# Products of the transposed probs with v for eight heads at a time

## The edit

The products with v take eight heads at a time, so they come twice a tile, at steps 0 and 8. Each matmul has 512 columns in place of 256, and the whole PSUM bank is filled. The ring of transposed heads grows from 4 to 8 slots, that of untransposed heads shrinks from 16 to 12, so that both together stay at 20. The copies of the result (ScalarE, VectorE) are twice as wide and half as many, and every semaphore count that goes by groups follows.

```diff
     SCALE, LN_EPS, L2_EPS = 8.0, 1e-5, 1e-12
     MASKED = -1.5e38
     LAG_T, LAG_V = 8, 9
-    TR, PR, SR = 16, 4, 3
+    GROUP = 8
+    TR, PR, SR = 12, 8, 3
 
 
 
@@ -382,10 +383,10 @@
                             need(pe, norm2_done[0], U + 1)
                         elif p == 0:
                             need(pe, null_pT_ready, O + 1)
-                        if p % 2 == 0:
-                            need(pe, oTl_ready, 4 * O + p // 2 + 1)
+                        if p % 4 == 0:
+                            need(pe, oTl_ready, 2 * O + p // 4 + 1)
                         last = three(m1[:], oT_h[:, p, :], oT_l[:, p, :], wo_h[:, p, :], wo_l[:, p, :], p == 0, False)
-                        if p % 2:
+                        if p % 4 == 3:
                             last.then_inc(oT_used, 1)
                         if p == PAIRS - 1:
                             need(pe, null_pT_ready, O + 1)
@@ -399,22 +400,22 @@
                     need(pe, scaled, tile_of(bb, jj) * PAIRS + hh // 2 + 1)
                     need(pe, pT_odd if hh % 2 else pT_even, tile_of(bb, jj) * PAIRS + hh // 2)
                     for k in range(jj + 1):
-                        last = nc.tensor.transpose(pT_bank[hh % 2][:, k * P:(k + 1) * P], probs[:, hh, k * P:(k + 1) * P], ident[:])
+                        last = nc.tensor.transpose(pT_bank[hh % 2][:, k * P:(k + 1) * P], probs[:, s % TR, k * P:(k + 1) * P], ident[:])
                     last.then_inc(pT_made, 1)
                 piece(b, j, h)
 
 
                 bb, jj, hh, there = head_at(b, j, h, LAG_V)
-                if there and hh % QUAD == QUAD - 1:
-                    T, g = tile_of(bb, jj), hh // QUAD
-                    need(pe, pT_even, T * PAIRS + 2 * g + 2)
-                    need(pe, pT_odd, T * PAIRS + 2 * g + 2)
+                if there and hh % GROUP == GROUP - 1:
+                    T, g = tile_of(bb, jj), hh // GROUP
+                    need(pe, pT_even, T * PAIRS + 4 * g + 4)
+                    need(pe, pT_odd, T * PAIRS + 4 * g + 4)
                     if g == 0:
                         need(pe, v_copied, T + 1)
-                    need(pe, oTl_ready, 4 * T + g)
+                    need(pe, oTl_ready, 2 * T + g)
                     for k in range(jj + 1):
                         for i in range(2):
-                            last = nc.tensor.matmul(o_bank[i * DH:(i + 1) * DH, 0:2 * P], v[:, k, :],
+                            last = nc.tensor.matmul(o_bank[i * DH:(i + 1) * DH, :], v[:, k, :],
                                                     probs[:, TR + i:TR + PR:2, k * P:(k + 1) * P],
                                                     start=(k == 0), stop=(k == jj))
                     last.then_inc(pv_made, 1)
@@ -484,7 +485,7 @@
                 if there and hh % 2 == 0:
                     T = tile_of(bb, jj)
                     need(act, pT_made, T * H + hh + 1)
-                    need(act, pv_made, T * 4 + hh // QUAD)
+                    need(act, pv_made, T * 2 + hh // GROUP)
                     n = (jj + 1) * P
                     nc.scalar.activation(probs[:, TR + hh % PR, 0:n], pT_bank[0][:, 0:n], ACT.Copy).then_inc(pT_even, 1)
                 up, (ub, uj) = real(b, j, 1), where(b, j, 1)
@@ -521,11 +522,11 @@
                         need(act, scores_made, (V - 1) * H + 4 * i + 4)
                         nc.scalar.activation(q_hh[:, 4 * i:4 * i + 4, :].rearrange("p c n -> p (c n)"), m0[:], ACT.Copy).then_inc(qTh_ready, 1)
                 ob, oj, hh, there = head_at(b, j, h, LAG_V)
-                if there and hh % QUAD == QUAD - 1:
-                    O, g = tile_of(ob, oj), hh // QUAD
-                    need(act, pv_made, 4 * O + g + 1)
-                    need(act, oT_used, 4 * (O - 1) + g + 1)
-                    nc.scalar.activation(oT_h[:, 2 * g:2 * g + 2, :].rearrange("p c n -> p (c n)"), o_bank[:, 0:2 * P], ACT.Copy).then_inc(oTh_ready, 1)
+                if there and hh % GROUP == GROUP - 1:
+                    O, g = tile_of(ob, oj), hh // GROUP
+                    need(act, pv_made, 2 * O + g + 1)
+                    need(act, oT_used, 2 * (O - 1) + g + 1)
+                    nc.scalar.activation(oT_h[:, 4 * g:4 * g + 4, :].rearrange("p c n -> p (c n)"), o_bank[:], ACT.Copy).then_inc(oTh_ready, 1)
                 if up and h == KT_AT:
                     hl, hm = new_keys(uj)
                     need(act, kT_made, U + 1)
@@ -545,7 +546,7 @@
                 if there:
                     T, n = tile_of(eb, ej), (ej + 1) * P
                     need(act, biased, T * H + e + 1)
-                    nc.scalar.activation(probs[:, e, 0:n], probs[:, e, 0:n], ACT.Exp, bias=neg_max[:, ej % 2, e:e + 1],
+                    nc.scalar.activation(probs[:, (T * H + e) % TR, 0:n], probs[:, (T * H + e) % TR, 0:n], ACT.Exp, bias=neg_max[:, ej % 2, e:e + 1],
                                          scale=-1.0, accum_out=sums[:, ej % 2, e:e + 1]).then_inc(exp_done, 1)
                     if e % QUAD == QUAD - 1:
                         q = slice(e - QUAD + 1, e + 1)
@@ -647,16 +648,16 @@
                         lo_half(nc.vector, q_l1[0:DH, 4 * i:4 * i + 4, :].rearrange("p c n -> p (c n)"), m0[0:DH, :],
                                 q_hh[0:DH, 4 * i:4 * i + 4, :].rearrange("p c n -> p (c n)")).then_inc(qTl_ready, 1)
                 ob, oj, hh, there = head_at(b, j, h, LAG_V + 1)
-                if there and hh % QUAD == QUAD - 1:
-                    O, g = tile_of(ob, oj), hh // QUAD
-                    need(dve, oTh_ready, 4 * O + g + 1)
-                    lo_half(nc.vector, oT_l[:, 2 * g:2 * g + 2, :].rearrange("p c n -> p (c n)"), o_bank[:, 0:2 * P],
-                            oT_h[:, 2 * g:2 * g + 2, :].rearrange("p c n -> p (c n)")).then_inc(oTl_ready, 1)
+                if there and hh % GROUP == GROUP - 1:
+                    O, g = tile_of(ob, oj), hh // GROUP
+                    need(dve, oTh_ready, 2 * O + g + 1)
+                    lo_half(nc.vector, oT_l[:, 4 * g:4 * g + 4, :].rearrange("p c n -> p (c n)"), o_bank[:],
+                            oT_h[:, 4 * g:4 * g + 4, :].rearrange("p c n -> p (c n)")).then_inc(oTl_ready, 1)
                 bb, jj, hh, there = head_at(b, j, h, LAG_T)
                 if there and hh % 2:
                     T = tile_of(bb, jj)
                     need(dve, pT_made, T * H + hh + 1)
-                    need(dve, pv_made, T * 4 + hh // QUAD)
+                    need(dve, pv_made, T * 2 + hh // GROUP)
                     n = (jj + 1) * P
                     nc.vector.tensor_copy(probs[:, TR + hh % PR, 0:n], pT_bank[1][:, 0:n]).then_inc(pT_odd, 1)
                 for half, bank in ((0, m1), (1, m0)):
@@ -732,8 +733,8 @@
                     if h == 0:
                         need(dve, neg_null_s_done, T + 1)
                     need(dve, scores_made, T * H + h + 1)
-                    need(dve, pT_made, (T - 1) * H + h + 1)
-                    nc.vector.tensor_tensor_reduce(out=probs[:, h, 0:n], in0=score_bank[(j * H + h) % SR][:, 0:n],
+                    need(dve, pT_made, T * H + h - TR + 1)
+                    nc.vector.tensor_tensor_reduce(out=probs[:, (T * H + h) % TR, 0:n], in0=score_bank[(j * H + h) % SR][:, 0:n],
                                                    in1=bias[:, h, S - n:S], scale=-1.0,
                                                    scalar=neg_null_s[:, j % 2, h:h + 1], op0=ALU.add, op1=ALU.min,
                                                    accum_out=neg_max[:, j % 2, h:h + 1]).then_inc(biased, 1)
@@ -801,7 +802,8 @@
                     nc.gpsimd.tensor_tensor(null_p[:, qj % 2, :, q], null_e[:, qj % 2, q].unsqueeze(1).to_broadcast([P, 3, QUAD]),
                                             rden[:, qj % 2, q].unsqueeze(1).to_broadcast([P, 3, QUAD]), ALU.mult).then_inc(null_p_done, 1)
                     for lo in (qh - 3, qh - 1):
-                        nc.gpsimd.tensor_tensor(probs[:, lo:lo + 2, 0:n], probs[:, lo:lo + 2, 0:n],
+                        at = (T * H + lo) % TR
+                        nc.gpsimd.tensor_tensor(probs[:, at:at + 2, 0:n], probs[:, at:at + 2, 0:n],
                                                 rden[:, qj % 2, lo:lo + 2].unsqueeze(2).to_broadcast([P, 2, n]), ALU.mult).then_inc(scaled, 1)
                 for i in range(4):
                     if h == NORM_AT[i] and real(b, j, NORM_TILE[i]):
@@ -818,7 +820,7 @@
                 if real(b, j) and h == (3 if j else 10):
                     T = tile_of(b, j)
                     if j == 0:
-                        need(pool, pv_made, T * 4)
+                        need(pool, pv_made, T * 2)
                     need(pool, kv_copied, T + 1)
                     nc.gpsimd.tensor_copy(v[:, j, :], kv[:, j % 2, DH:2 * DH]).then_inc(v_copied, 1)
                 if up and h == Q_DONE[1] + 2:
```

## What the kernel has to compute

```python
q = (xn @ Wq).reshape(b, n, HEADS, DIM_HEAD).transpose(0, 2, 1, 3)
k, v = (kv[..., :DIM_HEAD], kv[..., DIM_HEAD:])
...
sim = jnp.einsum('bhid,bjd->bhij', q, k) * SCALE
sim = sim + attn_bias
sim = jnp.where(causal, neg, sim)
attn = jax.nn.softmax(sim, axis=-1)
out = jnp.einsum('bhij,bjd->bhid', attn, v)
out = out.transpose(0, 2, 1, 3).reshape(b, n, HEADS * DIM_HEAD)
return ln(out @ Wout, g_out)
```

## Baseline

| | |
|---|---|
| time, median of 3 runs | 2231.18 us (2230.73 to 2231.86) |
| the profiled execution: time, span | 2227.9 us, 2226.1 us |
| TensorE matmul busy | 2044.3 us (92%) |
| TensorE weight load busy | 1569.7 us (71%) |
| VectorE busy | 1807.4 us (81%) |
| ScalarE busy | 1337.6 us (60%) |
| GpSimd busy | 1222.6 us (55%) |
| chain that ended last | TensorE 68%, VectorE 22%, issue 7% |
| granted TensorE clock, mean | 0.99 |

### One profiled run, no edit

The page is one execution under the profiler, slowest core; times in us unless marked ns, Lnnn a source line. Parts: engine busy times, 40 slices in busy tenths (PEclk is TensorE's granted clock), DMA queues, the critical chain, the costliest instruction groups (busy, mean ns, idle before and its releaser), DMA issues.

```text
span 2226.1 us, 42723 instructions
## 1 busy us (share of the span) xinstructions
PE 2044.3 (92%) x12600; PEld 1569.7 (71%) x12600; DVE 1807.4 (81%) x5399; ACT 1337.6 (60%) x4101; POOL 1222.6 (55%) x1552
## 2 busy tenths in 40 slices
PE   4589999999999999999999999999999999999997
PEld 1267777777777777777777777777777777777775
DVE  6478788888878888887888888788888888888885
ACT  2156566666656666665666666666665666666663
POOL 0055565565565556556555656556565655655553
PEclk9789999999999999999999999999999999999999
DMA  4200000000000000000000000000000000000000
GB/s 134 92 1 21 11 20 21 15 17 20 21 11 20 19 13 21 20 11 21 20 12 20 21 20 11 21 20 12 20 21 20 11 21 20 12 20 21 13 14 15
DMA packets 28419, 48.80 MB, mean 22 GB/s; under 512 B 4368, under 2 KB 6928, under 8 KB 28192
## 3 DMA queue, kind: packets, MB, share of 16 engines
q1 hardware_dynamic: 28192, 46.07, 6.6%
HBM read 29.24 MB, written 16.82 MB: 21 GB/s over the span
## 4 chain that ended last, share of the span: by engine, by line
PE 68%; DVE 22%; issue 7%; DMA 1%; POOL 1%; SPq 1%; ACT 1%; DVEq 0%; POOLq 0%; ACTq 0%
PE bank L324 11%; PE bank L326 11%; PE bank L325 11%; PE bank L417 10%; PE bank L402 8%; PE bank L435 6%; DVE probs L736 5%; PE bank L436 5%; DVE q_l L221 3%; PE bank L377 3%; DVE q_norm L701 2%; DVE y L728 2%; DVE probs L661 2%; DVE xT_l L221 2%; DVE o_st L721 2%
## 5 line engine op out<-in xcount | busy, mean ns | idle before, releaser
L548 ACT ACTIVATE probs<-probs,neg_max 128x512 f32<-128x512 f32 (+3 forms) x1024 | 575.9, 562 | 580.1 <-DVE neg_max L736 566.5
L736 DVE CUSTOM_DVE_ANT_0 probs<-bank,bias,neg_null_s 128x512 f32<-128x512 f32 (+3 forms) x1024 | 557.0, 544 | 282.7 <-PE bank L436 273.9
L804 POOL TENSOR_TENSOR probs<-probs,rden 128x1024 f32<-128x1024 f32 (+3 forms) x512 | 645.1, 1281 | 0.0
L402 PE MATMUL bank<-ident,probs 128*128 128x128 f32 x2560 | 455.9, 276 | 22.0 <-ACT probs L489 13.1
L801 POOL TENSOR_TENSOR null_p<-null_e,rden 128x12 f32<-128x12 f32 x256 | 53.5, 209 | 694.9 <-DVE rden L752 694.8
L402 PEld LDWEIGHTS bank<-ident,probs 128*128 128x128 f32 x2560 | 316.0, 141 | 91.1 <-issue 52.6
L417 PE MATMUL bank<-probs,v 128*64 128x256 f32 x2560 | 334.2, 390 | 23.2 <-issue 23.1
L489 ACT ACTIVATE probs<-bank 128x512 f32<-128x512 f32 (+3 forms) x512 | 217.1, 424 | 186.0 <-PE bank L417 184.9
L435 PE MATMUL bank<-k_hl,q_hh 128*128 128x256 f32 (+2 forms) x768 | 297.6, 388 | 0.0
L417 PEld LDWEIGHTS bank<-probs,v 128*64 128x64 f32 x2560 | 166.3, 136 | 144.6 <-issue 92.8
L436 PE MATMUL bank<-k_hm,q_l 128*128 128x256 f32 (+2 forms) x768 | 260.0, 339 | 0.0
(11 more groups left out here) (135 smaller groups left out, 3871.6 us busy)
## 6 DMA issues: line engine op xcount, KB each, us to landing
x_in<-in_x SPq DMA_DIRECT2D x64, 256.0 KB, 2.9
out<-y SPq DMA_DIRECT2D x64, 256.0 KB, 3.2
probs<-bias_table SPq DMA_DIRECT2D x4, 1024.0 KB, 10.1
probs<-in_L_cond_Wq SPq DMA_DIRECT2D x1, 2048.0 KB, 13.9
probs<-in_L_cond_Wout SPq DMA_DIRECT2D x1, 2048.0 KB, 14.9
bias<-in_L_cond_w SPq DMA_DIRECT2D x1, 1024.0 KB, 9.0
mask_u<-in_mask_BxS_bf SPq DMA_DIRECT2D x16, 64.0 KB, 3.3
bias<-in_L_cond_b SPq DMA_DIRECT2D x2, 256.0 KB, 6.6
```

What stands on the lines that cost most here:

```text
L402: last = nc.tensor.transpose(pT_bank[hh % 2][:, k * P:(k + 1) * P], probs[:, hh, k * P:(k + 1) * P], ident[:])
L548: nc.scalar.activation(probs[:, e, 0:n], probs[:, e, 0:n], ACT.Exp, bias=neg_max[:, ej % 2, e:e + 1], scale=-1.0, accum_out=sums[:, ej % 2 ...
L736: nc.vector.tensor_tensor_reduce(out=probs[:, h, 0:n], in0=score_bank[(j * H + h) % SR][:, 0:n], in1=bias[:, h, S - n:S], scale=-1.0, scal ...
L804: nc.gpsimd.tensor_tensor(probs[:, lo:lo + 2, 0:n], probs[:, lo:lo + 2, 0:n], rden[:, qj % 2, lo:lo + 2].unsqueeze(2).to_broadcast([P, 2, ...
```

## On the chip

About level: a run takes 0.3% less time than it did.

The changed kernel takes 2223.0 us in the median (2220.69 to 2227.07), against 2230.73 us for the kernel before on the same chip: a ratio of 0.997, with a 95% interval of 0.9958 to 0.9981. It is faster by 7.7 us where 20 were forecast, and the forecast range ended at 2185 and 2238.

A forecast was written before the change was run, and what follows sets the result against it. TensorE, busy 92% of the span, sets the pace, VectorE leading around tile borders. Savings of 30 us and 70 us leaving step 4, against 50 us at the border, leave 50, over half lost from step 12: 2211 us, 2185 to 2238.

The forecast's parts named there:

- A burst that vanishes saves its fixed part: TensorE's products with v: 128 of 256 bursts vanish, each saving 0.23 us, about 30 us of TensorE time.
- The columns of step 12 move to step 8, those of step 4 to step 0: Streamed columns: from 12 to 8 within the stretch TensorE leads; from 4 to 0, 1.1 us a tile, into the border.
- The border gets longer by about 0.8 us a tile: Tile border: late scores of head 0 and VectorE's doubled first subtraction of oT cost 0.8 us a tile, about 50 us.
- 70 us leave step 4: Step 4 of each tile: its burst goes into that at step 0, so 70 us leave step 4.
- Over half of what is left is lost to VectorE from step 12 on: From step 12 on: VectorE leads, its own work hardly shrinks, and over half of the 50 us left is lost.
- The other way round: Tile border, lengthened by step 0's doubled burst: full 1.1 us a tile lost, nothing regained, 2245 us; slower given 0.21.
- The smaller ring costs nothing: Ring of untransposed heads: costs nothing, as TensorE transposes head s-8 before the scores of head s; the ring needs s-12.

## Looking back

### Why the prediction missed the size

The forecast was 2211 us, 20 us less than before; the kernel came out 7.7 us faster, at 2223.0 us. The main cause: TensorE did its work faster, as foreseen, but gave most of the time back at step 5 of the 16 steps of a tile. There the query projection overwrites a PSUM bank out of which VectorE must first take null_pT, the transposed probs of the null key, and TensorE waits for that. The wait rose from 2.8 to 49.7 us. With y, VectorE's last operation on an output tile, moved from just ahead of null_pT to just behind it, and nothing else, the wait fell to 7.5 us and the kernel from 2223.0 to 2184.0 us; in the kernel before the same move took it from 2229.4 to 2222.7 us only. Below, a burst is the products with v of one group of heads, one after another on TensorE, and the border is the stretch from about step 14 of a tile to step 4 of the next, in which the prediction saw VectorE lead.

- *A burst that vanishes saves its fixed part, about 0.23 us, 30 us in all.* Right in kind, too small. The step without its burst (4) lost 1.44 us, the step that took the columns over (8) gained 1.06, so 0.38 us a burst and, with two a tile, about 49 us; TensorE's busy time fell by 38.2 us. The entry and the fixed part of the burst were counted, but not the slower start behind it: 0.34 us from the first score matmul to the second (1152.03 to 1152.37 us in the trace before) where neighbours are 0.23 us apart. With bursts of eight heads made of 256-column matmuls the kernel took 2223.9 us: the number of bursts pays, not the width.
- *The columns of step 12 move to step 8, those of step 4 to step 0.* Wrong way round. A product of eight heads waits for the eighth, so work can only go later: from 4 to 8, and from 12 to step 0 of the next tile. It was thus the columns of step 12, out of the stretch where TensorE leads, that went into the border.
- *The border gets longer by about 0.8 us a tile, from the late scores of head 0 and the wider subtraction of oT.* The size was right: TensorE's steps 0 to 3 went from 8.12 to 8.87 us, 0.75 us more. The wider subtraction is part of it: with the one of step 1 cut in two of 256 columns, and the second put at step 5, step 3 came back by 0.28 us.
- *70 us leave step 4.* This is the step that failed. 1.44 us a tile did leave step 4, some 92 us over 64 tiles, but 0.98 us a tile, 63 us, came back at step 5. The prediction took the border to end at step 4, and put nothing down for a wait behind it, of which the trace before shows only 2.8 us. VectorE's lead really lasted until it had done null_pT, and the burst of step 4 stood in front of that wait and hid it.
- *Over half of what is left is lost to VectorE from step 12 on.* Wrong. Step 12 got shorter by 1.44 us and steps 13 to 15 didn't change. The loss sits in the border of the next tile. That the forecast still came within 12 us is in part luck: it counted some 30 us of loss from step 12 on that didn't come, and left out the 63 us at step 5.
- *The other way round, the border costs its full 1.1 us a tile, nothing comes back, and the kernel takes 2245 us.* This number doesn't come out of its terms: 1.1 us a tile is 70 us, which gives 2301 us, or 2231 us if the 70 us that leave step 4 are set against it.
- *The smaller ring costs nothing.* The waits bear it out: VectorE's operation that fills the ring waits 0.3 us in all for the transposes that free it.

The balance per tile: the two bursts that vanish give 0.76 us, and 0.07 us of it is left (32.68 to 32.61 us). With y behind null_pT in both kernels 0.61 us is left (32.58 to 31.97 us). Of the 0.15 us between 0.76 and 0.61, 0.05 us are the falls of the clock that the last section shows, three of them in that trace and 1.0 us each; the rest stays in the border, and no run took it apart further.

### What to carry to other kernels

A wait list shows what TensorE waits for with its present work, not what it would wait for without it. Before counting the removal of work as gain, look up when every semaphore that the next instruction needs is really raised (here null_pT: done at 1131.67 us and needed at 1132.34 us in one tile of the trace before, 0.67 us of slack under a burst of 1.45 us) and what the engine that raises it does just ahead of that; an operation that nobody waits for soon, put in front of one that is waited for, costs up to its length as soon as the cover is gone (here step 5 got 0.66 us shorter with the 0.75 us of y out of the way). And grouping this work in bigger lumps paid by the number of starts and ends it saved; as a lump waits for its last part, it can only move work later.

### What the runs showed of the hardware

One operation of VectorE, the product of q_raw with rnorm (128x256, both operands in SBUF), takes 0.41 us at its shortest and up to 2.13 us in the changed kernel. Who delays it can be seen at step 2 of a tile that opens a sequence. The timeline of GpSimd and VectorE in the changed kernel:

```profile
1160.69 3.74 POOL L806 TENSOR_TENSOR probs<-probs,rden 128x1024 f32<-128x1024 f32 x2
...
1162.59 2.12 DVE L702 TENSOR_TENSOR q_norm<-q_raw,rnorm 128x256 f32<-128x256 f32 x1
```

The same place in the changed kernel with the subtraction of oT at step 1 cut in two:

```profile
1146.80 3.93 POOL L806 TENSOR_TENSOR probs<-probs,rden 128x1024 f32<-128x1024 f32 x2
...
1148.43 0.54 DVE L702 TENSOR_TENSOR q_norm<-q_raw,rnorm 128x256 f32<-128x256 f32 x1
```

GpSimd's two operations take about 1.87 us each in the first timeline, so one ends and the next begins near 1162.56. VectorE's product comes at 1162.59, just too late, and ends at 1164.71, when the second is over (1164.43) and 0.28 us more have gone. In the second timeline it comes 0.27 us earlier against GpSimd's start, still under the first GpSimd operation, and ends at 1148.97 us, again 0.28 us behind the end of that operation (1148.69). There GpSimd's second operation is the one that gets longer: the two together take 3.93 us in place of 3.74. Over the 16 such tiles the mean of the product is 2.02 us in the changed kernel and 0.53 us in the other, and that difference, 1.49 us, is about the 1.44 us by which the period of these tiles fell. In the kernel before the product takes 1.98 us at this place, so this delay is no part of what the change lost. In the other tiles the cut moved the same product the wrong way: it got longer there by 0.23 to 0.28 us, and those tiles gained only 0.05 to 0.39 us. That the product waits for the whole of a GpSimd operation is read from these two timelines; no run took GpSimd's operation away.

The Trainium skill, page "SBUF — State Buffer", section "SBUF: two separate sides", says that VectorE, for an operation with two operands in SBUF, and GpSimd, for one that reads SBUF, share a pair of ports that whichever starts first holds for its whole instruction, while the other is fully blocked. These two timelines agree: the product took 2.12 us when the second GpSimd operation had begun before it, and 0.54 us when it came ahead of that one.

Matmuls of 256 and of 512 columns stream equally fast here: a burst of 16 records of 256 columns and one of 8 records of 512 hold TensorE for 1.95 and 1.94 us. The Trainium skill, page "TensorE: Matmul & The Clock Gate", section "Step-by-step: what each phase is for", has the gap between matmuls that follow each other as their number of columns, with a small fixed rest, and a drain that overlaps the next one; the run with 256-column matmuls, at 305.3 us of busy time against 303.7, agrees.

The fixed 0.38 us of a burst was more than the 0.23 us expected. The products with v use 64 columns of the array, the matmuls just ahead of a burst and behind it all 128 (the profile's 128*64 and 128*128). The Trainium skill, page "TensorEngine Tiling (Array Packing)", section "Key Properties", says that TensorE drains when the tiling mode changes. The traces agree in that the cost goes by the number of bursts, 0.38 us for each one that vanished; that the drain is what costs it no run here shows, since none ran the products over 128 columns.

The granted TensorE clock differs between the two kernels. Between 180 and 2150 us of the span it stays at 2.4 GHz in the trace of the kernel before. In that of the changed kernel it falls to 1.2 GHz four times, near 803, 1326, 1455 and 1848 us, each time in steps 3 to 5 of a tile with j = 1, behind two waits of step 3, in which TensorE sat idle for 0.48 and 0.70 us. At the third fall the starts of the matmuls of 144 columns go from 0.11 to 0.21 us apart. These four tiles took 0.6 to 1.0 us longer than the others of their kind, 3 us in all. With the subtraction of oT cut in two the trace of the changed kernel has no such fall. Over the changed kernel's seven runs the mean granted clock goes from 0.983 to 0.988, and the slowest run has the lowest (2227.07 us) and the fastest the highest (2220.69 us); in the twelve runs of the kernel before beside the experiments it is 0.988 to 0.990. Why the clock falls there, no run took apart.
